# A one-element memset on GpSimd between indirect DMAs of a graph network kernel

**Trace summary.** One profiled execution on the slowest core, in us unless ns is written; L12 is line 12 of the kernel. 1 busy time (PEld: TensorE's weight loads), 2 busy tenths in 40 slices (PEclk: granted clock), 3 DMA queues, 4 the chain that ended last, 5 costly groups with the idle time before them and its releaser, 6 DMA issues. The chain is left out here.

```text
span 10897.3 us, 370029 instructions
## 1 busy us (share of the span) xinstructions
PE 7456.8 (68%) x126133; PEld 6346.5 (58%) x126134; DVE 6610.3 (61%) x16043; ACT 5997.0 (55%) x16241; POOL 7558.6 (69%) x9327
## 2 busy tenths in 40 slices
PE   6666666655687777777777877777777756445666
PEld 5444444444576666766666766666666646445566
DVE  7444444455538888357774377763388883664686
ACT  2555555555439999358884388863399962001000
POOL 2777777777658887468885588860188855774786
PEclk8555555555699999899998999989999989557776
DMA  6222222189996666675555855568966649667887
GB/s 238 70 65 69 68 67 69 60 275 323 265 341 204 203 203 195 228 260 169 169 170 162 320 171 170 168 103 333 366 201 201 201 128 351 195 195 246 290 259 198
DMA packets 1244259, 2171.14 MB, mean 199 GB/s; under 512 B 293739, under 2 KB 691324, under 8 KB 1217150
## 3 DMA queue, kind: packets, MB, share of 16 engines
q1 hardware_dynamic: 913886, 1129.25, 33.1%
q0 software_dynamic: 217824, 515.78, 16.4%
q10 hardware_dynamic: 112320, 523.03, 12.0%
HBM read 1321.38 MB, written 845.82 MB: 199 GB/s over the span
## 5 line engine op out<-in xcount | busy, mean ns | idle before, releaser
L638 POOL DMA_INDIRECT by_src<-sort_rec,slots x1560 | 1543.4, 989 | 651.0 <-issue 650.1
L1311 POOL DMA_INDIRECT NEAR<-spread_f,gather_ids_l x1368 | 1320.7, 965 | 338.0 <-issue 253.1
L1386 ACT ACTIVATE z_l<-z_l,stat_l 128x64 f32<-128x64 f32 x5472 | 1438.1, 336 | 0.0
L772 PE MATMUL bank<-hots_t 104*128 104x512 bf16 (+3 forms) x1568 | 612.3, 466 | 724.4 <-ACT junk L597 724.0
L1474 PE MATMUL bank<-m_l,NEAR 128*128 128x64 bf16 x5472 | 558.3, 193 | 522.8 <-issue 397.2
L1474 PEld LDWEIGHTS bank<-m_l,NEAR 128*128 128x128 bf16 x5472 | 492.4, 97 | 567.2 <-issue 557.6
L1320 POOL TENSOR_TENSOR rest_l<-m_l 128x512 f32<-128x512 f32 x684 | 716.8, 1048 | 141.5 <-DVE m_l L1374 131.6
L772 PEld LDWEIGHTS bank<-hots_t 104*128 104x128 bf16 x1568 | 217.4, 139 | 1023.2 <-ACT junk L597 836.5
L1486 PE MATMUL bank<-wm_diag,zr_t_l 128*128 128x128 f32 x5472 | 806.2, 291 | 0.0
L1486 PEld LDWEIGHTS bank<-wm_diag,zr_t_l 128*128 128x128 f32 x5472 | 673.9, 194 | 156.7 <-issue 156.7
L1300 POOL TENSOR_TENSOR piece_l<-rest_l 128x512 bf16<-128x512 f32 x684 | 712.2, 1041 | 59.9 <-POOL rest_l L1320 12.1
(11 more groups left out here) (386 smaller groups left out, 26879.6 us busy)
## 6 DMA issues: line engine op xcount, KB each, us to landing
spread_f<-unit_rows_a ACTq DMA_DIRECT2D x342, 512.0 KB, 5.8
hot_t_l<-dst_hots_t SPq DMA_DIRECT2D x456, 256.0 KB
NEAR<-dst_hots SPq DMA_DIRECT2D x456, 256.0 KB, 3.2
unit_hot_a<-src_hots_t SPq DMA_DIRECT2D x342, 256.0 KB, 4.1
dst_hots<-NEAR SPq DMA_DIRECT2D x228, 256.0 KB, 2.4
dst_hots_t<-hot_t_l SPq DMA_DIRECT2D x228, 256.0 KB, 2.1
NEAR<-dst_hots_t SPq DMA_DIRECT2D x114, 512.0 KB, 12.2
spread_f<-sum_unit_rows ACTq DMA_DIRECT2D x114, 512.0 KB, 6.0
```

Of the source, the lines that this page charges most:

```text
L638: pool.indirect_dma_start(out=by_src, out_offset=bass.IndirectOffsetOnAxis(ap=slots[h][:, j:j + 1], axis=0), in_=rec[h][:, j, :], in_offse ...
L772: pe.matmul(to, lhsT=cols[:, t * P:width], rhs=cols[:, 0:width], start=True, stop=False, skip_group_check=True)
L1311: pool.indirect_dma_start(out=far_in[h % WA][:, g * GT:(g + 1) * GT, :].rearrange("p j f -> p (j f)"), out_offset=None, in_=spread_f, in_o ...
L1386: last = act.activation(z[h % WA][:, t, :], z[h % WA][:, t, :], ACT.Relu, scale=stat[h % WA][:, 2, t:t + 1])
```

**Timings so far.**

- time, median of 3 runs: 10883.43 us (10881.87 to 10885.55)
- the profiled execution: its own time, its span: 10899.04 us, 10897.3 us
- GpSimd (POOL) busy: 7558.6 us, 69% of the span
- TensorE, VectorE, ScalarE busy: 7456.8, 6610.3, 5997.0 us
- scatters of the sort: 1,560, starting from 186.7 to 2204.1 us
- gathers of the two sum passes: 2 x 456, starting from 9234.4 to 9852.7 and from 10163.0 to 10840.1 us

**Reference program.**

```python
edge_index = jnp.stack([src, dst])
h = relu(layernorm(x)); x = x + _L0_gnn_ref(h, edge_attr_16, edge_index, ...)   # 3 rounds of messages
h = relu(layernorm(x)); x = x + _L1_gnn_ref(h, edge_index, edge_attr_32, ...)   # gated messages, summed by src
h = relu(layernorm(x)); x = x + _L2_gnn_ref(h, edge_index)
h = relu(layernorm(x)); x = x + _L3_gnn_ref(h, edge_index, edge_attr_32, ...)

# _L2_gnn_ref
msgs = jnp.take(x, src, axis=0)
out = jax.ops.segment_sum(msgs, dst, num_segments=x.shape[0])

# _L3_gnn_ref
msg = jnp.concatenate([x[row], edge_attr], axis=1) @ W1 + b1
agg = jax.ops.segment_sum(msg, col, num_segments=x.shape[0])
out = jnp.concatenate([x, agg], axis=1) @ W2 + b2
```

**Patch.** A tile `between` is added. After each indirect DMA of a full step of the sort, and after each of a step of a sum pass, GpSimd writes zero to one element of it, and the write counts up a semaphore. Ahead of a step GpSimd waits until the writes of the steps before are done. Nothing reads the tile.

```diff
+        between = sb("between", [P, OC])
...
                         pool.wait_ge(s["aimed"], i * WS + h + 1)
+                        at_least(pool, s["between"], OC * (i * WS + h))
                         pool.sem_inc(turn, 1)
                         for j in range(OC):
                             pool.indirect_dma_start(
                                 out=by_src, out_offset=bass.IndirectOffsetOnAxis(ap=slots[h][:, j:j + 1], axis=0),
                                 in_=rec[h][:, j, :], in_offset=None).then_inc(scattered[h], 16)
+                            pool.memset(between[0:1, j:j + 1], 0.0).then_inc(s["between"], 1)
...
+                        at_least(pool, s["between"], UG * st)
                         pool.sem_inc(turn, 1)
                         for g in range(UG):
                             col = h % 2 * UG + g
                             pool.indirect_dma_start(
                                 out=rows_in[h][:, g * GT:(g + 1) * GT, :].rearrange("p j f -> p (j f)"), out_offset=None,
                                 in_=spread_f, in_offset=bass.IndirectOffsetOnAxis(ap=ids[h // 2][:, col:col + 1], axis=0),
                             ).then_inc(rows_ready[h], 16)
+                            pool.memset(between[0:1, g:g + 1], 0.0).then_inc(s["between"], 1)
```

More of the change, by code:

```diff
@@ L527, in sort_edges @@
                 "hots_ready", "hots_turned", "turned_sb", "grown", "moved", "looked", "picked", "compared_s", "compared_v",
-                "ranked_v", "ranked_s", "here", "slot", "there", "there_i", "slotted", "aimed", "constant")}
+                "ranked_v", "ranked_s", "here", "slot", "there", "there_i", "slotted", "aimed", "constant", "between")}
             staged = [sem(f"staged{h}") for h in range(WS)]
@@ L2253, in sum_pass @@
             steps = NG // UG
-            s = {n: sem(f"{name}_{n}") for n in ("ids", "acc_ps", "rest", "last", "rest_e", "last_e")}
+            s = {n: sem(f"{name}_{n}") for n in ("ids", "acc_ps", "rest", "last", "rest_e", "last_e", "between")}
             acc_added = [sem(f"{name}_acc_added{g}") for g in range(UG)]
```

**Effect.** Run time went up by 2.6%.

The change makes the kernel slower: 11166.55 us (11159.49 to 11179.59, 8 runs) against 10884.49 us (10880.9 to 10891.16, 8 runs), a ratio of 1.0259 with a 95% interval of 1.0248 to 1.027. That is 282 us more, where 48 us less had been forecast.

A forecast was written before the change was run, and what follows sets the result against it. The prediction took GpSimd to bound the sort, with small writes shortening its 0.30 us gaps: -55 us in the sort, -7 us in the first sum pass, +15 us in the last, about -48 us, giving 10,835 us (range 10,770 to 10,910).

The forecast's parts named there:

- GpSimd bounds the sort, and all of it is on the path: Sort: 1,560 scatters, one every 1.27 us, fill 2,018 us; each stage ends in a barrier behind GpSimd.
- So the gap would become the write's own length plus about 0.16 us: Gap after each indirect DMA: 0.25 to 0.27 us with a memset instead of 0.30 us, 0.04 us less per scatter.
- forecast gain of 55 us in the sort and 7 us in the first sum pass: 1,365 gaps within sort steps at -0.04 us each; 342 gaps of the first sum pass at -0.02 us each.
- The 195 gaps between steps hold the wait for the last memset, which I take to eat the gain there: Sort, between steps: the wait for the last memset cancels the gain of 0.04 us per gap.
- +15 us in the last pass, a memset stretched as the copy was: Last sum pass: memset held up like the copy (0.48 us instead of 0.20 us), about 0.05 us on some 300 gaps.
- The strongest way to the other side: Write stretched to 0.2 us: 0.06 us more on 1,560 scatters and 912 gathers, about 11,030 us; slower by over 0.2%: 0.19.
- the terms of -55, -7 and +15 us: Forecast changes for the sort, first sum pass and last pass, summed in the prediction to about -48 us.

**Why the prediction was wrong.**

The forecast was 10,835 us, 0.4% faster, and the measured time is 11,167 us, 2.6% slower. The main cause is the wait that came with the memsets. A step is eight scatters in the sort and four gathers in a sum pass. GpSimd waits ahead of each step for its own last memset, so nothing of the next step is made ready under the last indirect DMA of the step before: its sequencer passed the waits of a step 15.5 us ahead of the step's first scatter before the change, and 0.78 us ahead after it. The gap between two indirect DMAs is then 0.90 us in place of 0.31 us in the sort, 194 times, and 0.92 and 0.94 us in place of 0.39 and 0.52 us in the sum passes. With all memsets in place and the wait asking for one step less, the kernel took 10,890 us, as before the change; with one memset in a step, the one waited for, it took 11,179 us.

Point by point:

- **GpSimd bounds the sort, and all of it is on the path: right.** The sort grew by 135 us, which is the growth of its gaps, 141 us, less 6 us that the scatters were shorter.
- **"So the gap would become the write's own length plus about 0.16 us", 0.25 to 0.27 us with a memset: wrong.** The 0.09 us of the memset were read rightly, but the gap within a step stayed at 0.305 us, to a thousandth of what it was. The runs fit the larger of two times: 0.305 us from one indirect DMA to the next, and the length of the write plus 0.16 us. Copies of 0.20 us in place of the memsets made it 0.37 us in the sort. The row from which the rule was taken, a copy of 0.20 us, lies where both forms give 0.36 us, so it could not tell them apart. This took away the whole forecast gain of 55 us in the sort and 7 us in the first sum pass.
- **"The 195 gaps between steps hold the wait for the last memset, which I take to eat the gain there": wrong in size, and the step that decided the sign.** It was priced at 0.04 us and cost 0.60 us each, 116 us in the sort; in the sum passes, where it was priced at nothing, it cost 59 and 48 us. The waits that a step had before are met early and vanish in the gap of 0.305 us, so that gap says nothing of what a wait costs when it is met late. A row of the kernel before did say it, though. The first gather of each sum pass waits for GpSimd's own copy of the ids, the instruction just ahead of it, and starts 0.86 us after the copy's end (0.84 us in the last pass), where the gather behind the next copy, which it does not wait for, starts after 0.16 us:

```profile
9233.32 0.19 POOL L2297 COPY sum_ids<-run_ids 128x8 int32<-128x8 int32 x1 [16.49 <-ACTq L2262]
9234.38 0.99 POOL L2311 DMA_INDIRECT NEAR<-spread_f,sum_ids  x1 [0.86 <-POOL sum_ids L2297]
```

With a memset in place of the copy that makes a gap of 0.09 + 0.86 = 0.95 us, against the 0.90 us measured. The Trainium skill, page "Advanced Engine Details and Errata", section Sequencer Loop, says that an engine instruction is pushed into a queue and does its waiting there, and that others can be read and queued while ucode executes. The trace agrees on the queueing ahead: before the change the sequencer passed a step's waits with 11 or 12 scatters still to start. The wait for the memset stops the sequencer itself, which moved on 0.03 us after the memset's end. With the wait met one indirect DMA earlier, the last memset of a step being left out, the kernel took 10,901 us, so one scatter of 0.97 us and its gap were enough to hide the 0.78 us.
- **"+15 us in the last pass, a memset stretched as the copy was": wrong.** The 912 memsets of the sum passes took 88 to 92 ns, every one of them. Copies in their place took 193 to 1,274 ns. The Trainium skill, page "SBUF — State Buffer", section Who interferes with whom, says that a VectorE instruction with two SBUF inputs contends with a GpSimd instruction only if that reads SBUF. The trace agrees: the memset reads nothing, and 326 of the 912 lay wholly within one of VectorE's two subtractions without being longer.
- **"The strongest way to the other side", the memset stretched to 0.2 us and the time 11,030 us: wrong in its cause.** The sign came from the wait, not from the length of the write. With copies of 0.20 us in place of the memsets and the wait met a step earlier, the gap in the sort did become 0.37 us, but the kernel took 11,278 us, because copies and gathers of the sum passes are held up by VectorE on top of that.
- **The sum:** the terms of -55, -7 and +15 us give -47 us, not -48 us; this changes nothing.
- **Not forecast at all:** two things, both gone when the wait asked for one step less. In the first sum pass the stall brought the second gather of each step near the start of VectorE's subtraction, and the gathers took 42 us more. And 15 steps of the sort had a further gap of 1.9 us, 24 us in all. These are not the stall itself: with the last memset of a step left out the stall was gone, and they were still there at 1.2 us.

Left open: what GpSimd does in the 0.78 us between the wait's being met and the start of the indirect DMA, and what the gaps of 1.9 us are.

**What to carry to other kernels.**

An engine that waits for its own last instruction loses what it would have made ready for the next ones, here 0.6 us each time, although the instruction waited for took 0.09 us. Give the reused buffer a second set and ask for one step less, or leave one long instruction between the write and the wait: both cost nothing measurable or nearly so here (1.0 and 1.0012 of the time before). Before a gap is filled, look for a row that tells "the larger of" from "the sum of"; and price a wait by how late it is met, not by how cheap it looks where it is always met early. A stage's first step, where nothing lies ahead, can show the price of a wait met late, as the first gather of the sum pass did here.

**What the runs showed of the hardware.**

- Two indirect DMAs of GpSimd stand 0.305 us apart (never under 0.303 us), empty or with a memset of 0.09 us between them, in every stage of the kernels before and after. Nothing that was tried made it less.
- GpSimd's sequencer runs 11 or 12 instructions ahead of the engine where no wait stops it: 15.5 us in the sort before the change, when these were scatters alone, and 7.6 us with all memsets in place and the wait a step later. An indirect DMA that is the first of its step starts no sooner than 0.77 us after the sequencer has passed the step's waits, in the sort and the sum passes of all six kernels.
- An indirect DMA of GpSimd that starts 0.05 to 1.1 us into a subtraction of VectorE on 128x1024 f32 from SBUF (1.23 us long) is held, and ends 0.82 us after the subtraction's end. In the first sum pass, before and after the change, this held for every such gather to 0.02 us; in the changed kernel 83 of 456 started early in the first subtraction and took over 1.5 us in place of 0.95 us. With copies in place of the memsets 105 gathers started in the second subtraction, which writes bf16, and took 1.78 to 1.90 us. The 100 gathers of the changed kernel that started in VectorE's additions of 128x64, one input of which lies in PSUM, took 0.95 us in the mean. This is read from alignment in time; no run took a subtraction away.
- A memset on GpSimd is not touched by VectorE's work where a copy of 128x8 elements is stretched from 0.20 us to as much as 1.27 us.
